# Expert, attention, expert on one core: TensorE's expert loop written out, the start and the tail of the routing reordered

## The chip, the core and the metric

The kernel runs on one core of a Trainium2 chip. The metric is the device time of one execution in microseconds. The kernel before takes 1129.76 us (median of three runs, 1128.05 to 1131.62).

## What is computed

The input x is 8 x 512 tokens of 256 values. Three residual steps follow each other, each behind a layer norm without weights:

```python
x = x + 0.5 * ffn(layernorm(x))     # mixture of experts, top 2 of 8
x = x + attn(layernorm(x))          # fixed keys and values, 1024 of them
x = x + 0.5 * ffn(layernorm(x))     # the same experts again
```

The ffn takes softmax(x Wg), picks the best two of E = 8 experts for each token, gives each expert at most CAP = 1280 slots in order of the tokens (all first choices ahead of all second ones), computes gelu(a) * g with [a, g] = x W_in and F = 512, multiplies by W_out, and adds the two results of a token weighted by their normed gates. The attention computes g = gelu(x K^T), scales each row by sqrt(1024) / |g| and multiplies by V.

## The kernel before

**Layout.** The 4096 tokens are T = 32 tiles of 128, in CH = 8 chunks of CT = 4 tiles. x stays in SBUF. All matmuls that matter run as three products of a high and a low part (PRODUCTS, line 57): a weight, a slot or a key is split into HI, a rounded copy, and LO, the rest (value minus HI). HI is a copy on ScalarE, LO a subtraction on VectorE or GpSimd.

**Prologue (0 to 98.7 us), the routing of layer 0.** For each chunk: norm_first (line 1121, VectorE: statistics), power_b (line 352, GpSimd: the -0.5th power), norm_b (line 767, ScalarE: xn), xn_transposes (line 533, TensorE) and xnT_copy (line 754, ScalarE), router_logits (line 544, TensorE, into bank RT), route_choose (line 917, VectorE: best two, one-hot marks and their running sums), place (line 552, TensorE: ranks within an expert), route_place (line 975, VectorE: slot number, marks for the table; it ends with mark, line 943), code_partitions (line 792, ScalarE), marks (line 560, TensorE: the table of which token sits in which slot) and add_table (line 962, VectorE). ScalarE's order in the loop over r (lines 833 to 847) is xnT_copy(r, 0), norm_b(r + 1), code_partitions(r - 2), xnT_copy(r, 1), from r = 5 on also the HI copy of one of the four pieces of expert 0's weights. norm_b(r) for r >= XN = 4 writes a buffer of xn again and first waits (lines 770 to 773) until SyncE's store of chunk r - 4 to normed_tokens has landed. GpSimd's loop (lines 492 to 503) holds power_b(c + 3), then for chunks 0 to 3 a cast and a subtraction of a quarter of the attention's values (val), for chunks 4 to 7 the LO part of a weight piece (split, line 358). Ahead of that loop GpSimd starts four copies of x to token_sums from DRAM to DRAM (line 490). At chunk 2 TensorE also transposes the attention's keys (line 659), and VectorE makes their LO parts in chunks 4 to 7 (line 1147). route_rows (line 993) then turns the table into row numbers (rows_in at line 1003), and gates (line 1022) computes the gates.

**Expert layers.** Expert by expert, in chunks of SW = 256 slots (CPE = 5 for an expert, PAIR = 10 for a pair of experts, FT = 4 steps for a chunk). GpSimd gathers rows of normed_tokens by indirect DMA (load_slots, line 381, from a copy cur_in of the expert's rows_in), gathers and scatters token sums (lines 397 and 406); TensorE transposes the slots (line 584); ScalarE and VectorE split them (lines 803 and 1040); a step is front (12 matmuls, line 602), gelu on ScalarE, three operations on VectorE, and LAG = 2 steps later back (6 matmuls, line 615). The next expert's weights are split meanwhile. TensorE, ScalarE, VectorE, GpSimd and SyncE each run a hardware loop over the first three pairs (Fori, on TensorE line 624: STEPS = 40 steps an iteration) and have the fourth written out behind it. SyncE's load_weights (line 256) loads the next expert's w_raw piece by piece as each piece is split.

**Attention (484 to 706).** A step is one chunk of tokens against 128 keys: scores (line 679), gelu, HI copy and square on ScalarE, LO on VectorE, values three steps later (ALAG, line 695). The squares are summed on GpSimd (line 517). The routing of layer 1 runs along, two chunks behind: a chunk's sum of squares, its norm and addition to x (add_attention, line 1165) at steps 2 to 4 of the next chunk, its transposes, logits and place in the chunk after that, its marks one chunk later. So the loops run to CH + 2 or CH + 3, and the last three rounds hold no attention steps: this is the tail (706 to 750). There ScalarE copies all four weight pieces of expert 0 (line 891) and GpSimd splits them in one go (line 524), and xn_transposes has one bank, TP, for both halves.

## Time and profile before

| what | us |
|---|---|
| median of three runs | 1129.76 |
| the profiled execution, its own time | 1129.71 |
| its span | 1127.6 |
| TensorE busy, 7922 matmuls | 1024.2 (91%) |
| VectorE / ScalarE / GpSimd busy | 783.8 / 412.3 / 669.8 |
| prologue, to the first expert matmul | 98.74 |
| of it TensorE / VectorE busy | 55.91 / 74.56 |
| end of layer 0's matmuls to first scores | 471.2 to 486.7 |
| stretch of the tail, 706 to 750.45 | 44.45 |
| of it TensorE / VectorE busy | 16.22 / 29.04 |

The span runs from the first to the last instruction of the core; the rest of the execution's time lies around it. In a timeline row stand the start, the duration, the engine, the line of the kernel, the operation, what it writes and reads with the shapes, the count of merged instructions and, in brackets, how long the engine was idle before and what released it. "issue" means that nothing in the profile explains the wait.

### The profile page before, as it was taken

The numbers are of one execution on the slowest core, as the hardware profiler recorded it, in microseconds if no ns is written. First come the engines' busy times: TensorE is split into PE (matmuls) and PEld (weight loads), VectorE is DVE, ScalarE is ACT, GpSimd is POOL, SyncE is SP. The second block draws the span as 40 slices with busy tenths as digits, with TensorE's granted clock in tenths as the row PEclk, the third lists the DMA queues.
The fourth block names the chain that finished last, engine by engine and source line by source line (L and its number), as shares of the span: only waits on it lengthen the run. The fifth ranks groups of instructions, "written<-read, shape, count | busy, mean of one in ns | idle before, by whom it ended". The sixth has DMA issues, their size and how long they took to land. (4 is left out here: it accounts for less than half of the span.)

```text
span 1127.6 us, 22685 instructions
## 1 busy us (share of the span) xinstructions
PE 1024.2 (91%) x7922; PEld 992.5 (88%) x7922; DVE 783.8 (70%) x2350; ACT 412.3 (37%) x826; POOL 669.8 (59%) x698
## 2 busy tenths in 40 slices
PE   3865999999999999679999999459999999999996
PEld 3765999999899999669998889449999999999996
DVE  3996777677677786545566665666777787777764
ACT  3632322222222222166777776322222322222221
POOL 4425677676676776435444444346777776777764
PEclk9956999999999999889999999659999999999998
DMA  9424334333343322150111111134343243432220
GB/s 361 142 78 97 112 113 117 99 106 115 102 113 102 109 70 82 62 193 20 38 39 38 39 38 39 56 96 92 114 123 102 77 126 112 130 92 75 64 66 22
DMA packets 73734, 106.24 MB, mean 94 GB/s; under 512 B 21918, under 2 KB 54690, under 8 KB 73584
## 3 DMA queue, kind: packets, MB, share of 16 engines
q0 software_dynamic: 23680, 56.62, 17.9%
q1 hardware_dynamic: 49968, 48.45, 13.8%
q8 instruction: 57, 0.93, 0.3%
q14 instruction: 29, 0.24, 0.1%
HBM read 81.98 MB, written 37.95 MB: 106 GB/s over the span
## 5 line engine op out<-in xcount | busy, mean ns | idle before, releaser
L602 PE MATMUL bank<-xT,w_hl 128*128 128x256 f32 x3840 | 522.7, 286 | 6.5 <-issue 3.7
L602 PEld LDWEIGHTS bank<-xT,w_hl 128*128 128x128 f32 x3840 | 486.2, 193 | 7.7 <-issue 4.1
L808 ACT ACTIVATE act<-bank 128x256 f32<-128x256 f32 x320 | 122.9, 384 | 534.5 <-PE bank L602 534.5
L615 PE MATMUL bank<-w_hl,m_ring 128*128 128x256 f32 x1920 | 283.4, 283 | 4.6 <-DVE m_ring L1073 2.6
L615 PEld LDWEIGHTS bank<-w_hl,m_ring 128*128 128x128 f32 x1920 | 253.2, 192 | 6.2 <-DVE m_ring L1073 3.6
L1069 DVE TENSOR_TENSOR act<-act,bank 128x256 f32<-128x256 f32 x320 | 133.8, 418 | 148.7 <-ACT act L808 148.1
L385 POOL DMA_INDIRECT slots<-normed_tokens,cur_in x160 | 162.1, 1013 | 72.0 <-issue 32.6
L1073 DVE TENSOR_TENSOR m_ring<-act,m_ring 128x256 fp32r<-128x256 f32 x320 | 137.1, 428 | 10.9
L517 POOL TENSOR_TENSOR sqsum<-sqsum,sq 128x512 f32<-128x512 f32 x56 | 72.5, 1296 | 110.2 <-ACT sq L877 110.0
L410 POOL DMA_INDIRECT token_sums<-slots,cur_out x80 | 86.0, 1075 | 46.7 <-issue 23.7
L1071 DVE CAST m_ring<-act 128x256 fp32r<-128x256 f32 x320 | 103.2, 322 | 11.0
L410 POOL DMA_INDIRECT out_x<-slots,cur_out x80 | 84.7, 1059 | 39.3 <-issue 21.2
L1185 DVE TENSOR_TENSOR w_hl<-act,w_hl 128x512 fp32r<-128x512 f32 x64 | 48.7, 761 | 83.5 <-ACT w_hl L868 83.5
L401 POOL DMA_INDIRECT slots<-out_x,cur_out x80 | 83.6, 1045 | 35.8 <-issue 24.1
L702 PEld LDWEIGHTS bank<-val,w_hl 128*128 128x128 f32 x768 | 100.3, 191 | 5.0
L401 POOL DMA_INDIRECT slots<-token_sums,cur_out x80 | 84.1, 1051 | 33.2 <-issue 25.0
L691 PE MATMUL bank<-w_hl,keyT 128*128 128x512 f32 x384 | 102.6, 404 | 0.7 <-ACT w_hl L852 0.7
L702 PE MATMUL bank<-val,w_hl 128*128 128x256 f32 x768 | 101.9, 283 | 0.0
L1088 DVE SCALAR_TENSOR_TENSOR slots<-bank,slot_gate,slots 128x256 f32<-128x256 f32 x160 | 69.5, 475 | 24.5 <-DMA slots<-out_x,cur_out 9.3
L691 PEld LDWEIGHTS bank<-w_hl,keyT 128*128 128x128 f32 x384 | 69.3, 192 | 13.0 <-ACT w_hl L852 1.1
L340 POOL TENSOR_TENSOR rstd<-var,neg_half 128x4 f32<-128x4 f32 x32 | 33.3, 1041 | 58.3 <-DVE var L915 51.5
L584 PE MATMUL bank<-ident,slots 128*128 128x128 f32 x320 | 49.8, 280 | 14.3 <-DMA slots<-normed_tokens,cur_in 7.6
(135 smaller groups left out, 990.5 us busy)
## 6 DMA issues: line engine op xcount, KB each, us to landing
normed_tokens<-xn SPq DMA_DIRECT2D x16, 516.0 KB, 3.7
w_raw<-in_L_ffn_W_in SPq DMA_DIRECT2D x32, 256.0 KB, 3.1
w_raw<-in_L_ffn_W_in SPq DMA_DIRECT2D x16, 384.0 KB, 3.1
w_raw<-in_L_ffn_W_out SPq DMA_DIRECT2D x16, 384.0 KB, 3.4
x<-in_L_attn_inputs SPq DMA_DIRECT2D x8, 512.0 KB, 7.6
out_x<-x SPq DMA_DIRECT2D x8, 512.0 KB, 2.9
x<-token_sums SPq DMA_DIRECT2D x7, 512.0 KB, 7.3
slots<-normed_tokens,cur_in POOLq DMA_INDIRECT x160, 3.5
```

The source lines that it names most:

```text
L385: nc.gpsimd.indirect_dma_start(out=slot_in[q % IN_BUFS][:, s, :], out_offset=None, in_=xnorm, in_offset=bass.IndirectOffsetOnAxis(ap=cur_i ...
L401: nc.gpsimd.indirect_dma_start(out=sum_rows[q % 2][:, s, :], out_offset=None, in_=sums[layer], in_offset=bass.IndirectOffsetOnAxis(ap=cur_ ...
L410: nc.gpsimd.indirect_dma_start(out=sums[layer], out_offset=bass.IndirectOffsetOnAxis(ap=cur_out[:, q // CPE, n:n + 1], axis=0), in_=sum_ro ...
L517: nc.gpsimd.tensor_tensor(sqsum[:, c % 2, :], sqsum[:, c % 2, :], sq[:, n % 2, :], ALU.add).then_inc(sq_added, 1)
L602: mm = nc.tensor.matmul(bank[s % 4][:, half * SW:(half + 1) * SW], w_in_hl[:, (q // CPE) % 2, a, kt, f0:f0 + P], xT[:, q % 2, c, kt, 0:SW] ...
L615: mm = nc.tensor.matmul(bank[4 + q % 2][:, sl * D:(sl + 1) * D], m_ring[:, s % 4, a, sl * P:(sl + 1) * P], w_out_hl[:, q // CPE, c, ft, :] ...
L691: mm = nc.tensor.matmul(bank[n % 2][:], keyT[:, a, kt, st * P:(st + 1) * P], aT[:, c % 2, b, kt, :], start=(m == 0 and kt == 0), stop=(m = ...
L702: mm = nc.tensor.matmul(bank[2 + 2 * (c % 2) + t // 2][:, (t % 2) * D:(t % 2 + 1) * D], ring[:, n % RING, a, t * P:(t + 1) * P], val[:, b, ...
L808: nc.scalar.activation(m_act[:, s % 4, :], bank[s % 4][:, 0:SW], ACT.Gelu).then_inc(gelu_done, 1)
L1069: nc.vector.tensor_tensor(h, h, bank[s % 4][:, SW:2 * SW], ALU.mult).then_inc(hid_done, 1)
L1071: nc.vector.tensor_copy(m_ring[:, s % 4, HI, :], h).then_inc(hid_hi, 1)
L1073: nc.vector.tensor_tensor(m_ring[:, s % 4, LO, :], h, m_ring[:, s % 4, HI, :].bitcast(F32), ALU.subtract).then_inc(hid_ready, 1)
```

## The change

Seven edits go together.

1. TensorE's loop over pairs of experts is a Python loop: the 40 steps of each of the first three pairs are written out, with constants in the waits. The other engines keep their loops.
2. Prologue, VectorE and GpSimd: norm_first of chunks 0 to 5 (EARLY = 6) runs ahead of the first route_choose, instead of 0 to 2; each chunk has statistics of its own (kind_of), so the wait for xn_ready goes. The two one-hot comparisons of a chunk are one.
3. Prologue, TensorE and ScalarE: router_logits(0) comes ahead of chunk 1's transposes; the first two tiles of router_logits(c + 1) come ahead of place(c), the other two where the whole stood. norm_b(r + 1) comes ahead of xnT_copy(r, 0).
4. The values: HI on ScalarE and LO on VectorE in the steps of layer 0's last expert, no longer on GpSimd in the prologue.
5. The first expert's weights of both layers: pieces 0 and 1 are split on GpSimd, pieces 2 and 3 on VectorE (split_first), between route_rows and gates. SyncE waits for all four before it loads expert 1.
6. The first four chunks of slots are gathered straight from rows_in (load_first); the copy to cur_in comes after.
7. The tail is written out behind the loop of 8 chunks: the last values, then the routing of chunks 13 to 15 in an order of its own, with more banks (bank 2 for the second half of the transposes, bank 3 for the last sum of squares and totals, banks 0 and 1 for marks and place).

The diff, cut to its core:

```diff
+def load_first(q):
+    for s in range(SL):
+        n = q * SL + s
+        nc.gpsimd.indirect_dma_start(
+            out=slot_in[q][:, s, :], out_offset=None, in_=xnorm,
+            in_offset=bass.IndirectOffsetOnAxis(ap=rows_in[:, n:n + 1], axis=0)).then_inc(slot_loaded[q], 16)
...
 # GpSimd, prologue
-                if c < 4:
...
-                    link(nc.gpsimd.tensor_copy(val[:, HI, st, :], raw))
-                    nc.gpsimd.tensor_tensor(val[:, LO, st, :], raw, val[:, HI, st, :].bitcast(F32), ALU.subtract).then_inc(val_ready, 1)
-                else:
-                    split(0, 0, c - 4)
-            pool.wait_ge(val_ready, 4)
+                if c >= 4:
+                    if c < 6:
+                        split(0, 0, c - 4)
...
 # GpSimd, behind the attention loop
+            split(0, E, 0)
+            power_norm(CH - 1)
+            split(0, E, 1)
+            power_b(2 * CH - 1)
...
 # TensorE, experts
-                with pe.Fori(0, NPAIR - 1) as i:
+                for i in range(NPAIR - 1):
...
 # TensorE, prologue
+                if r == 0:
+                    router_logits(0)
-            router_logits(0)
             for c in range(CH):
+                if c + 1 < CH:
+                    pe.wait_ge(logits_read, c + 1)
+                    router_logits(c + 1, range(CT // 2))
                 if c >= 1:
                     pe.wait_ge(marks_ready, c)
                 place(c, bank[5])
...
-                        router_logits(c + 1)
+                        router_logits(c + 1, range(CT // 2, CT))
...
 # TensorE, behind the attention loop
+            for n in range(ATT_STEPS - ALAG, ATT_STEPS):
+                values(n)
+            pe.wait_ge(att_added, CH - 1)
+            sum_squares(CH - 1)
+            xn_transposes(2 * CH - 2, 0, tp_free)
+            xn_transposes(2 * CH - 2, 1, (att_added, CH - 1))
+            pe.wait_ge(agelu_done, ATT_STEPS)
+            marks(2 * CH - 3, bank[0])
+            pe.wait_ge(msq_ready, CH)
+            router_logits(2 * CH - 2)
+            place(2 * CH - 2, bank[1])
+            xn_transposes(2 * CH - 1, 0, (xnT_ready, KT * (2 * CH - 2) + 1))
+            xn_transposes(2 * CH - 1, 1, (xnT_ready, KT * (2 * CH - 2) + 2))
+            router_logits(2 * CH - 1)
+            pe.wait_ge(table_added, 2 * CH - 2)
+            marks(2 * CH - 2, bank[0])
+            pe.wait_ge(marks_ready, 2 * CH - 1)
+            place(2 * CH - 1, bank[1])
+            totals(1, bank[3])
+            pe.wait_ge(table_added, 2 * CH - 1)
+            marks(2 * CH - 1, bank[0])
...
 # ScalarE, prologue
             for r in range(2, CH + 2):
+                if r + 1 < CH:
+                    norm_b(r + 1)
                 if r < CH:
                     xnT_copy(r, 0)
-                if r + 1 < CH:
-                    norm_b(r + 1)
                 code_partitions(r - 2)
...
 # ScalarE, behind the attention loop
+            for m in range(2):
+                act_e.wait_ge(w_loaded[m], 16 * PIECE_DMAS[m] * (E + 1))
+                weights_hi(0, m)
+            norm_b(2 * CH - 2)
+            code_partitions(2 * CH - 3)
+            for kt in range(KT):
+                xnT_copy(2 * CH - 2, kt)
+            for m in range(2, PIECES):
...
+                weights_hi(0, m)
+            norm_b(2 * CH - 1)
+            code_partitions(2 * CH - 2)
+            for kt in range(KT):
+                xnT_copy(2 * CH - 1, kt)
+            code_partitions(2 * CH - 1)
...
 # VectorE
+            def split_first(layer):
+                for m in range(2, PIECES):
...
+                    nc.vector.tensor_tensor(w_hl[:, 0, LO, cols], w_raw[:, cols], w_hl[:, 0, HI, cols].bitcast(F32),
+                                            ALU.subtract).then_inc(w_split, 1)
...
-            for c in range(3):
+            for c in range(EARLY):
                 norm_first(c)
             dve.wait_ge(pool_const, 1)
             for c in range(CH):
                 route_choose(c)
-                if c + 3 < CH:
-                    norm_first(c + 3)
+                if c + EARLY < CH:
+                    norm_first(c + EARLY)
...
             route_rows(0, RT, bank[4])
+            split_first(0)
             gates(0)
...
 # VectorE, behind the attention loop
+            mean_square(CH - 1)
+            add_table(2 * CH - 3, bank[0])
+            attention_norm(CH - 1)
+            route_choose(2 * CH - 2)
+            route_place(2 * CH - 2, bank[1])
+            add_table(2 * CH - 2, bank[0])
+            route_choose(2 * CH - 1)
+            route_place(2 * CH - 1, bank[1])
+            route_rows(1, bank[3], bank[0])
+            split_first(1)
             gates(1)
```

mean_square and attention_norm hold what stood at steps 3 and 4 of the loop before (scaling the sum of squares; add_attention, statistics and norm of a chunk).

## Rows read from the trace of the kernel before

**Rows 1.** Windows, layer 1: stretch, length, busy PE, PEld, DVE, ACT, POOL; clock, DMA, GB/s.

```profile
840.00:1020.00 180.00, 180.00 (x1511) 180.00 (x1510) 137.51 (x355) 51.71 (x116) 129.01 (x133) 1.00 0.36 107
```

**Rows 2.** TensorE's timeline at the two turns of layer 0's loop.

```profile
197.64 1.67 PE L602 MATMUL bank<-xT,w_hl 128*128 128x256 f32 x12 [1.92 <-issue]
...
200.87 0.51 PE L615 MATMUL bank<-w_hl,m_ring 128*128 128x256 f32 x3 [1.20 <-issue]
...
291.71 1.66 PE L602 MATMUL bank<-xT,w_hl 128*128 128x256 f32 x12 [1.80 <-issue]
...
294.52 0.52 PE L615 MATMUL bank<-w_hl,m_ring 128*128 128x256 f32 x3 [0.79 <-issue]
```

**Rows 3.** DMA queues, packets and MB, 98.7 to 196, then 197.6 to 291.7.

```profile
q8 instruction: 8, 0.13, 0.5%
...
q8 instruction: 9, 0.15, 0.7%
```

**Rows 4.** VectorE's timeline in the prologue: logits read (L921), route_place starts (L978).

```profile
22.59 0.19 DVE L921 COPY logits<-bank 128x32 f32<-128x32 f32 x1 [11.13 <-PE bank L548]
...
42.52 0.22 DVE L978 TENSOR_TENSOR picked<-bank,onehot 128x64 f32<-128x64 f32 x1
...
69.61 0.23 DVE L978 TENSOR_TENSOR picked<-bank,onehot 128x64 f32<-128x64 f32 x1
...
73.77 0.19 DVE L921 COPY logits<-bank 128x32 f32<-128x32 f32 x1 [0.45 <-PE bank L548]
...
76.55 0.23 DVE L978 TENSOR_TENSOR picked<-bank,onehot 128x64 f32<-128x64 f32 x1
...
84.12 0.23 DVE L978 TENSOR_TENSOR picked<-bank,onehot 128x64 f32<-128x64 f32 x1
```

**Rows 5.** First stores, DMA queues from 19 to 30, ScalarE and TensorE behind.

```profile
14.76 17.14 SPq L242 DMA_DIRECT2D normed_tokens<-xn  x4
...
normed_tokens<-xn SPq DMA_DIRECT2D x1, 516.0 KB, 20.6
...
q0 software_dynamic: 112, 4.19, 103.3%
...
36.67 2.08 ACT L763 ACTIVATE xn<-x,shift,rstd 128x256 f32<-128x256 f32 x4 [2.51 <-POOL shift L347]
...
45.91 3.59 PE L659 MATMUL bank<-ident,w_raw 128*128 128x128 f32 x16
...
46.84 0.56 ACT L758 COPY xnT<-bank 128x512 f32<-128x512 f32 x1
```

**Rows 6.** VectorE's weight split (group by line) and its first slots_lo of both layers.

```profile
L1048 DVE TENSOR_TENSOR w_hl<-w_raw,w_hl 128x768 fp32r<-128x768 f32 x56 | 53.3, 951 | 0.0
...
97.99 0.69 DVE L1040 TENSOR_TENSOR xT<-bank,xT 128x512 fp32r<-128x512 f32 x1 [1.99 <-ACT xT L803]
...
749.70 0.69 DVE L1040 TENSOR_TENSOR xT<-bank,xT 128x512 fp32r<-128x512 f32 x1 [0.94 <-ACT xT L803]
```

**Rows 7.** Timeline of the tail and of layer 1's first wait.

```profile
712.85 1.66 DVE L1167 SCALAR_TENSOR_TENSOR x<-bank,rstd,x 128x256 f32<-128x256 f32 x4 [1.13 <-POOL rstd L340]
...
716.55 0.18 DVE L921 COPY logits<-bank 128x32 f32<-128x32 f32 x1
...
717.96 7.15 POOL L363 TENSOR_TENSOR w_hl<-w_raw,w_hl 128x768 fp32r<-128x768 f32 x4
...
721.64 1.85 DVE L939 TENSOR_TENSOR_SCAN prefix<-carry_mask,onehot 128x80 bf16<-128x80 bf16 x1
...
727.55 1.33 PE L568 MATMUL bank<-slots 128*128 128x160 bf16 x8 [2.81 <-DVE slots L957]
...
730.51 3.55 PE L548 MATMUL bank<-wg,xnT 128*128 128x8 f32 x16 [0.77 <-ACT xnT L758]
...
742.86 0.20 DVE L1003 TENSOR_SCALAR rows_in<-sq 128x80 int32<-128x80 f32 x1
...
777.36 0.98 PE L615 MATMUL bank<-w_hl,m_ring 128*128 128x256 f32 x6 [1.32 <-DVE m_ring L1073]
```

More of the change, by code:

```diff
@@ L219, in lna_bank, with xnT_bank, sumsq_bank, kind_of @@
             return bank[4] if c == 0 and kt == 1 else TP
+        def xnT_bank(r, kt):
+            return bank[2] if r >= 2 * CH - 2 and kt == 1 else TP
+        def sumsq_bank(c):
+            return bank[3] if c == CH - 1 else RT
+        def kind_of(r):
+            return 1 + (r if r < CH else r % 2)
         def xn_slot(r):
@@ L263, in experts @@
             def experts(layer):
-                load_weights(1, PIECES * layer * E)
+                sp.wait_ge(w_split, PIECES * (layer * E + 1))
+                load_weights(1)
                 add_gates(layer)
@@ L454, in experts @@
                     pool.wait_ge(slot_stored[b], 32)
+                for q in range(4):
+                    load_first(q)
                 copy_rows(cur_in, rows_in, 0, 0)
-                pool.wait_ge(cur_ready, copies[0])
-                for q in range(4):
-                    load_slots(q)
                 pool.wait_ge(rows_ready, 4 * (layer + 1))
@@ L509, in _ @@
             power_a(1)
-            for c in range(CH + 3):
+            for c in range(CH):
                 for st in range(ST):
                     n = c * ST + st
-                    if st >= 1 and n < ATT_STEPS:
+                    if st >= 1:
                         pool.wait_ge(sq_done, n + 1)
@@ L729, in _ @@
                         marks(CH + c - 3, RT)
-                    if st == 2 and 1 <= c <= CH:
+                    if st == 2 and c >= 1:
                         if c >= 3:
@@ L790, in weights_hi, with values_hi @@
                 nc.scalar.copy(w_hl[:, b, HI, cols], w_raw[:, cols]).then_inc(w_hi, 1)
+            def values_hi(m):
+                if m == 0:
+                    act_e.wait_ge(val_loaded, 32)
+                nc.scalar.copy(val[:, HI, 2 * m:2 * m + 2, :], val_raw[m // 2][:, m % 2 * 2:m % 2 * 2 + 2, :]).then_inc(val_hi, 1)
             def code_partitions(g):
@@ L811, in front @@
                     b = q // CPE
+                    if ft == 0 and q % CPE and last and b == 1 and layer == 0:
+                        values_hi(q % CPE - 1)
                     if ft == 0 and q % CPE and not (last and b == 1):
@@ L856, in _ @@
                 lna_hi(0, kt)
-            for c in range(CH + 3):
+            act_e.wait_ge(val_ready, 4)
+            for c in range(CH):
                 for st in range(ST):
@@ L881, in _ @@
                         code_partitions(CH + c - 3)
-                    if st in (1, 2) and 2 <= c < CH + 2:
+                    if st in (1, 2) and c >= 2:
                         xnT_copy(CH + c - 2, st - 1)
@@ L1076, in front @@
                         slots_lo(i, q + 1)
+                    if ft == 0 and q % CPE and last and q >= CPE and layer == 0:
+                        values_lo(q % CPE - 1)
                     if ft == 0 and q % CPE and not (last and q >= CPE):
@@ L1177, in _, with mean_square, attention_norm @@
                 lna_lo(0, kt)
-            for c in range(CH + 2):
+            def mean_square(c):
+                dve.wait_ge(sumsq_done, c + 1)
+                nc.vector.tensor_scalar(var[:, ATT, :], sumsq_bank(c)[:, 128:128 + CT], 1.0 / S, None, ALU.mult).then_inc(msq_ready, 1)
+            def attention_norm(c):
+                dve.wait_ge(norm_ready, c + 1)
+                dve.wait_ge(av_done, ST * (c + 1))
+                for t in range(CT):
+                    ins = add_attention(c, t)
+                ins.then_inc(att_added, 1)
+                dve.wait_ge(att_added, c + 1)
+                for t in range(CT):
+                    ins = norm_stats(kind_of(CH + c), CT * c + t)
+                link(ins)
+                norm_var(kind_of(CH + c), varb_ready)
+            for c in range(CH):
                 stats_steps = {0: 0, 2: 1, 3: 2, 6: 3} if c else {2: 0, 3: 1, 4: 2, 6: 3}
```

125 lines of the change are left out of this document (53 added, 72 removed).

## The prediction

> **What bounds the kernel now.** I read the stretches of the windows view first, then TensorE's timeline with the idle time in front of each piece, then the same stretch for all engines where TensorE stands idle. In the body of an expert layer TensorE is busy without a gap: 180.00 of 180.00 us [rows 1], and attention between 484 and 706 us is almost as full. So nothing that VectorE, ScalarE or GpSimd do in there matters, and a gain can only come from four places where TensorE waits: the prologue up to its first expert matmul at 98.7, the loop turns of layer 0, the seam between the layers (471 to 487, which the change leaves alone), and the tail of attention from 706 to about 750.
>
> The loop turns are the stretches "idle before ... issue" in front of L602 and L615: 1.92 and 1.20 at the first turn of layer 0, 1.80 and 0.79 at the second [rows 2]. No engine released them. The DMA lines of the same stretches show a queue called instruction: 8 packets in layer 0's first pass, 9 in its second [rows 3]. The same two turns fall inside rows 1 for layer 1, and there is no gap there at all. In the prologue VectorE is the busiest engine, with a hole of 11.13 us until the first router logits [rows 4]. In the tail GpSimd splits the first expert's weights for 7.15 us, four times 1.8, and three small VectorE operations beside it, of which the last stands in the rows, are stretched to 1.7 to 1.9 each (1.85 for the last) [rows 7], where a small one of 64 elements takes 0.22 [rows 4]: the one shown ends with the third split. So GpSimd's split holds VectorE up.
>
> **TensorE's loop written out.** It removes 1.92 + 1.20 + 1.80 + 0.79 = 5.7 us from layer 0 [rows 2]. In layer 1 it removes nothing, as there is no gap to remove [rows 1]. What it adds is instructions to fetch: layer 1 would fetch some 8 pieces a pass, as layer 0's first pass does without a gap in front of any matmul [rows 3]. I take 0 for that, bounded above by the 1.20 to 1.92 that a late piece cost at a turn. Gain 5.7; the ends are 4.5 and 5.7.
>
> The Trainium skill (Runtime: NRT & Kernel Launch, section Instruction fetch mechanics) says that fetching runs ahead only in sequence, and that a taken branch out of the window in the engine's memory stalls until its page is fetched. By it each of the four turns would pay, and the gain would be about twice as large; for layer 1 the trace disagrees (180.00 of 180.00).
>
> **Prologue.** Three more norm_first move ahead of chunk 0's routing. They lie in the hole of 11.13 us [rows 4], so they cost nothing, and the loop over chunks loses them. The casts of val leave GpSimd for the steps of layer 0's last expert, where ScalarE and VectorE no longer split weights: nothing, since TensorE has no gap there; if that cover were gone, some 2.5 us of VectorE (four subtractions of 512 columns, beside 0.951 for 768 [rows 6]). Chunk 0's logits go ahead of chunk 1's transposes, and the first half of the next logits ahead of place. By itself this would start each chunk some 3 us earlier: two groups of transposes at 0.9 and two copies at 0.56 no longer stand ahead of the first logits [rows 5].
>
> But ScalarE's norm_b(r+1) now stands ahead of xnT_copy(r, 0), and norm_b(4) waits for the store of chunk 0. That store is issued at 14.76 and lands 20.6 later, at 35.4, since from 19 to 30 the DMA engines move the 4.19 MB of GpSimd's copies [rows 5]. In the kernel before nothing waited for it: norm_b(4) ran at 36.67, for another reason [rows 5]. Now the copy of chunk 3, the mark code of chunk 1 and through them TensorE are queued behind it: 35.4 + 2.08 (norm) + 0.56 (copy) + 0.9 (four transposes, a quarter of the 3.59 for sixteen) + 0.56 (copy) + 1.8 (half of the 3.55 of logits) + about 0.9 for place and the marks in between = 42.2 [rows 5, 7]. Before, route_place(2) started at 42.52 [rows 4]. So the early start is lost: gain 0.3 up to there.
>
> From chunk 2 to 3 TensorE sets the pace: sixteen key transposes 3.59, two groups of transposes 1.8, logits 3.5, marks 1.3, place 0.3, together 10.5 at the lower rate [rows 5, 7]; the last third may run at the full clock, so I take 9.6. After that VectorE sets it. Its period without norm_first is in the trace: route_place(5) at 69.61 to route_place(6) at 76.55 is 6.94, of which 0.45 is waiting for logits that now come earlier: 6.5 [rows 4]. Four such periods are 26.0. So route_place(7) starts at 42.2 + 9.6 + 26.0 = 77.8 instead of 84.12 [rows 4]: 6.3. Two of the four splits stay on GpSimd inside this loop; each can hold a VectorE operation for 0 to 1.6 (1.85 less its own 0.2, rows 7). I take half, 1.6 for both: 4.7.
>
> Behind the last chunk load_first drops the copy of rows_in and the wait for it (about 1 us), but two splits now stand on VectorE ahead of gates, 2 x 0.951, while VectorE had 1.99 idle ahead of its first slots_lo [rows 6]. So VectorE, not the slot loads, is late next, and the start of the matmuls keeps its distance from rows_in. Prologue: 4.7; the ends are 0 and 9.3 (6.3 with both holds missed, and 3 more if the store were not felt).
>
> **Tail.** TensorE now runs the last values, the sum of squares, chunk 14's transposes into two banks and marks(13) in one go. add_attention of the last chunk, at 712.85 before, then starts when marks(13) is added to the table; I put that at 711.0, from L1167's place in the queue, 1.9 earlier, with ends 0 and 3. The split of 7.15 no longer lies beside route_choose(14). That ran from 716.55 to 723.49, 6.9, where the same routine takes 2.3 (2.78 from 73.77 to 76.55, less the 0.5 of add_table): 4.6 gained [rows 4, 7]. From there to the logits of chunk 15 at 730.51 were 7.0. Its second transposes no longer wait for the first copy (0.9 and the 0.77 that TensorE waited for it), and marks(14), 1.33, no longer stand ahead of them: 2.4 [rows 5, 7]. One wait is new: marks(14) now come behind logits(15), and VectorE's add_table(14) is queued ahead of route_choose(15), so that choice waits for 1.33 of marks and 0.5 of table: -1.8. Sum 1.9 + 4.6 + 2.4 - 1.8 = 7.1, and rows_in moves from 742.86 to 735.8 [rows 7].
>
> Here VectorE had only 0.94 idle ahead of slots_lo, and gets 1.90 of splits: -1.0 [rows 6]. The slot loads, which start the chain of gates, stores and sums that ends in the wait of 1.32 at 777.36, come the full 7.1 earlier and TensorE only 6.1, so 1.0 of that wait goes [rows 7]. Tail: 7.1; ends 4.5 and 9.5.
>
> **Sum.** 5.7 + 4.7 + 7.1 = 17.5. The profiled execution took 1129.71, 0.05 from the median of the three runs: 1129.71 - 17.5 = 1112.2.
>
> **Rivals.**
> 1. The store is not felt: it lands earlier, or TensorE catches up at the full clock. Prologue 4.7 + 3, time 1109.2. For it: the order of queued transfers is only known from one trace. Against: nothing ahead of it in the queues changes. 0.17.
> 2. The turns stay, so that the change doesn't do this part: the gaps come from the stream of instructions and not from the branch. Time 1117.9. Against: in layer 0 both gaps come at a turn, and 8 packets pass without one. 0.07.
> 3. Every turn pays, in layer 1 too, as by the rule above: 5.7 more, 1106.5. Rows 1 show no gap to gain. 0.02.
> 4. The holds hit both times, the keys cost 10.5 and the tail gains only 4.5: prologue 4.7 - 1.6 - 0.9 = 2.2, and 1129.71 - 5.7 - 2.2 - 4.5 = 1117.3. 0.08.
> 5. Slower: the straight code makes TensorE wait at the edge of fetched pieces. There are about 8 a pass [rows 3], 48 in the six passes written out. At the 1.20 of a second gap [rows 2] that is 58 us, and 1170. It turns the forecast round from 17.5 / 48 = 0.36 us a piece. Against: the first pass of layer 0 takes 8 pieces without a gap. 0.03.
>
> **How the numbers follow.** The forecast has 0.60, the rivals 0.37, and 0.03 is left for no change, by losses that I don't see. The low end takes the upper ends of prologue and tail (5.7 + 9.3 + 9.5 = 24.5), the high end the lower ones with a little gain in the prologue (5.7 + 0 + 4.5 = 10.2): 1105.2 to 1119.5. It leaves out rival 5 and some of the corners. About 0.3% is what a measurement of this kernel can tell from no change. Only rival 5 is slower, 0.03; no change 0.02; faster 0.95.
>
> **What would show it.** TensorE's timeline without idle "issue" in front of L602 or its new line near 197 and 291; instruction packets all through layer 1. In the prologue a wait of ScalarE before the norm of chunk 4 that ends at 35.4, released by a DMA; route_place(3) no earlier than before, and from there 6.5 a chunk. The first expert matmul near 94. In the tail no operation of route_choose over 0.5, VectorE waiting for marks(14), and both splits on VectorE between rows_in and the gates. Wrong would be: chunk 3 earlier by 3 us or more, a gap in layer 1, or a tail stretched by the wait for marks(14).

## The result, and the profile after

The kernel after the change takes 1117.14 us (median of 4 runs, 1116.08 to 1117.96), the kernel before beside it 1130.69 (4 runs): a ratio of 0.9881, with a 95% interval of 0.9863 to 0.9899. It is 13.5 us faster, where 17.5 were forecast (1112.2); 1117.1 lies inside the range of 1105.2 to 1119.5. Of all the runs below, one (of pe_loop_64_later, 1691.54 us) came at a mean granted clock of 0.56 where the others have 0.94 to 0.96, and its kernel's ratio leaves it out.

The profiled execution of after took 1117.96 us, its span is 1116.1, 11.5 less than the 1127.6 of before. To place those 11.5 us, compare the starts that only one thing can move: the first expert matmul, the end of layer 0, the first scores, the first expert matmul of layer 1. TensorE's timeline of before (start, length, idle before and who ended it):

```profile
98.74 1.65 PE L602 MATMUL bank<-xT,w_hl 128*128 128x256 f32 x6 [1.40 <-DVE xT L1040]
...
470.25 0.97 PE L615 MATMUL bank<-w_hl,m_ring 128*128 128x256 f32 x6 [0.46 <-DVE m_ring L1073]
...
486.67 7.14 PE L691 MATMUL bank<-w_hl,keyT 128*128 128x512 f32 x24 [0.68 <-ACT w_hl L852]
...
750.45 2.93 PE L602 MATMUL bank<-xT,w_hl 128*128 128x256 f32 x12 [1.40 <-DVE xT L1040]
```

and the same pieces after (L602 has become L621, L615 L634, L691 L714), with the two new waits of layer 1 at the end:

```profile
94.64 1.65 PE L621 MATMUL bank<-xT,w_hl 128*128 128x256 f32 x6 [2.57 <-DVE xT L1103]
...
460.41 0.98 PE L634 MATMUL bank<-w_hl,m_ring 128*128 128x256 f32 x6 [0.56 <-DVE m_ring L1136]
...
476.88 8.48 PE L714 MATMUL bank<-w_hl,keyT 128*128 128x512 f32 x24 [0.68 <-ACT w_hl L899]
...
734.15 2.93 PE L621 MATMUL bank<-xT,w_hl 128*128 128x256 f32 x12 [2.40 <-DVE xT L1103]
...
839.57 0.98 PE L634 MATMUL bank<-w_hl,m_ring 128*128 128x256 f32 x6 [3.29 <-DVE m_ring L1136]
...
933.11 1.46 PE L634 MATMUL bank<-w_hl,m_ring 128*128 128x256 f32 x6 [2.59 <-DVE m_ring L1136]
```

| stretch | before | after | gain | forecast |
|---|---|---|---|---|
| start to first expert matmul | 98.74 | 94.64 | 4.1 | 4.7 |
| from there to the last matmuls of layer 0 | 371.51 | 365.77 | 5.7 | 5.7 |
| from there to the first scores | 16.42 | 16.47 | -0.05 | 0 |
| scores to the first expert matmul of layer 1 | 263.78 | 257.27 | 6.5 | 6.1 |
| from there to the end | 377.15 | 381.95 | -4.8 | +1.0 |

The first four lines came out close to the forecast. The last was forecast as a gain and is a loss: 5.88 us of TensorE waiting for VectorE at 839.57 and 933.11, where the layer-1 stretch of before had not a gap [rows 1]. The waits that VectorE had caused there before, the 1.32 at 777.36 [rows 7] and two smaller ones behind it, are gone.

What VectorE did then, in its timeline at the first of the two:

```profile
831.98 0.87 DVE L1153 SCALAR_TENSOR_TENSOR slots<-bank,slot_gate,slots 128x256 f32<-128x256 f32 x2
838.30 0.42 DVE L1132 TENSOR_TENSOR act<-act,bank 128x256 f32<-128x256 f32 x1 [5.45 <-issue]
838.76 0.29 DVE L1134 CAST m_ring<-act 128x256 fp32r<-128x256 f32 x1
839.09 0.43 DVE L1136 TENSOR_TENSOR m_ring<-act,m_ring 128x256 fp32r<-128x256 f32 x1
...
931.84 0.42 DVE L1132 TENSOR_TENSOR act<-act,bank 128x256 f32<-128x256 f32 x1 [4.62 <-ACT act L853]
```

It stands still for 5.45 us for nothing that the profile shows ("issue"), between the last step of one turn of its loop over pairs and the first of the next. At 931.84 it is 4.62 us; there the profile names ScalarE, but ScalarE's activation for that step ran at 926.24 and ended at 926.62. TensorE has work in hand for the first 2.2 us of the first stall (5.45 less 3.29), and then waits. The DMA queues of after from 830 to 842 us (packets, MB, share):

```profile
q14 instruction: 3, 0.02, 0.7%
q8 instruction: 1, 0.02, 0.6%
```

and the two instruction queues over the whole span, on the page of before and then on that of after:

```profile
q8 instruction: 57, 0.93, 0.3%
q14 instruction: 29, 0.24, 0.1%
...
q8 instruction: 63, 1.03, 0.4%
q14 instruction: 39, 0.32, 0.1%
```

### The profile page after: what moved, and what is told of

It reads as the page before. It is cut to its first block, busy times and chain, and to the rows that moved or that the text cites. A ratio compares the mean times of both kernels' runs of the same rounds, so it can differ in the third digit from the quotient of the medians.

```text
span 1116.1 us, 22334 instructions
## 1 busy us (share of the span) xinstructions
PE 1023.9 (92%) x7922; PEld 993.9 (89%) x7922; DVE 775.4 (69%) x2342; ACT 413.8 (37%) x830; POOL 663.1 (59%) x686
## 4 chain that ended last, share of the span: by engine, by line
PE 81%; DVE 5%; DMA 2%; issue 1%; ACT 1%; POOL 1%; POOLq 0%; SPq 0%; DVEq 0%
PE bank L621 40%; PE bank L634 20%; PE bank L714 7%; PE bank L727 7%; PE bank L603 3%; PE bank L566 1%; PE bank L587 1%; DMA normed_tokens<-half_gate 1%; DMA slots<-normed_tokens,rows_in 1%; PE bank L699 1%; PE bank L736 1%; PE bank L557 1%; DVE idx L984 0%; DVE w_hl L1270 0%; ACT w_hl L916 0%
## 5 line engine op out<-in xcount | busy, mean ns | idle before, releaser
L621 PE MATMUL bank<-xT,w_hl 128*128 128x256 f32 x3840 | 523.3, 286 | 5.0 <-DVE xT L1103 5.0
L621 PEld LDWEIGHTS bank<-xT,w_hl 128*128 128x128 f32 x3840 | 487.0, 193 | 5.8 <-DVE xT L1103 5.8
L634 PE MATMUL bank<-w_hl,m_ring 128*128 128x256 f32 x1920 | 283.6, 284 | 6.9 <-DVE m_ring L1136 6.9
L634 PEld LDWEIGHTS bank<-w_hl,m_ring 128*128 128x128 f32 x1920 | 253.6, 192 | 8.1 <-DVE m_ring L1136 8.1
L409 POOL DMA_INDIRECT slots<-normed_tokens,cur_in x144 | 149.0, 1035 | 66.2 <-issue 27.8
L1270 DVE TENSOR_TENSOR w_hl<-act,w_hl 128x512 fp32r<-128x512 f32 x64 | 44.2, 691 | 88.5 <-ACT w_hl L916 88.5
L425 POOL DMA_INDIRECT slots<-token_sums,cur_out x80 | 86.5, 1081 | 30.9 <-issue 23.9
L714 PE MATMUL bank<-w_hl,keyT 128*128 128x512 f32 x384 | 104.0, 408 | 0.7 <-ACT w_hl L899 0.7
L714 PEld LDWEIGHTS bank<-w_hl,keyT 128*128 128x128 f32 x384 | 70.2, 195 | 13.4 <-ACT w_hl L899 1.1
L803 ACT ACTIVATE xn<-x,shift,rstd 128x256 f32<-128x256 f32 x94 | 48.7, 591 | 36.9 <-POOL shift L363 26.4
```

The source lines that it names most:

```text
L409: nc.gpsimd.indirect_dma_start(out=slot_in[q % IN_BUFS][:, s, :], out_offset=None, in_=xnorm, in_offset=bass.IndirectOffsetOnAxis(ap=cur_i ...
L425: nc.gpsimd.indirect_dma_start(out=sum_rows[q % 2][:, s, :], out_offset=None, in_=sums[layer], in_offset=bass.IndirectOffsetOnAxis(ap=cur_ ...
L621: mm = nc.tensor.matmul(bank[s % 4][:, half * SW:(half + 1) * SW], w_in_hl[:, (q // CPE) % 2, a, kt, f0:f0 + P], xT[:, q % 2, c, kt, 0:SW] ...
L634: mm = nc.tensor.matmul(bank[4 + q % 2][:, sl * D:(sl + 1) * D], m_ring[:, s % 4, a, sl * P:(sl + 1) * P], w_out_hl[:, q // CPE, c, ft, :] ...
L714: mm = nc.tensor.matmul(bank[n % 2][:], keyT[:, a, kt, st * P:(st + 1) * P], aT[:, c % 2, b, kt, :], start=(m == 0 and kt == 0), stop=(m = ...
```

## Experiments

Three questions: what makes VectorE stall in layer 1; whether TensorE's old gaps have the same cause; and what the prologue and the tail are worth part by part. Ratios are to the kernel before, timed beside each kernel, so after itself stands at 0.9881 (0.9863 to 0.9899).

**VectorE's loop written out as well.**

```diff
-                with dve.Fori(0, NPAIR - 1) as i:
+                for i in range(NPAIR - 1):
```

> The kernel after the change, with VectorE's loop over pairs of experts written out as well. Theory A (the two new TensorE waits in layer 1, 3.29 us at 839.57 and 2.59 us at 933.11, come from VectorE's own turn of its loop, where it stands still for 5.45 and 4.62 us): both waits and VectorE's idle ahead of them go, and the time falls by about 5.9 us, from 1117.1 to about 1111.3. Rival B (VectorE is late there for another reason, such as ScalarE's half of the activation or a PSUM bank): the waits stay, and the time stays within 1.5 us of 1117.1. Rival C (instructions without a loop cost VectorE stalls of their own): new idle of VectorE elsewhere in the loop of layer 0 or layer 1, and a time above 1117.

1112.75 us (5 runs), ratio 0.9849 (0.9824 to 0.9874). The waits at the turns are gone from layer 1. But the median is 4.4 us lower and not 5.9, with an interval that still meets that of after, and its timeline of TensorE has waits elsewhere:

```profile
121.47 0.98 PE L634 MATMUL bank<-w_hl,m_ring 128*128 128x256 f32 x6 [1.10 <-DVE m_ring L1136]
...
272.62 0.98 PE L634 MATMUL bank<-w_hl,m_ring 128*128 128x256 f32 x6 [1.12 <-DVE m_ring L1136]
...
763.53 0.98 PE L634 MATMUL bank<-w_hl,m_ring 128*128 128x256 f32 x6 [1.09 <-DVE m_ring L1136]
```

In front of the first of them VectorE waits for a gather of token sums (3.83 us ahead of its accumulation at 119.43, ended by that DMA). A wait of this kind, some 26 us behind the first expert matmul of a layer (the first and the third of these lines), stands in most of these profiles with a size that differs: 0.17 in layer 0 of after, 1.32 in layer 1 of before [rows 7]. So Theory A holds by the trace, and single profiles differ by a wait of 0 to 3 us that lies far from the turns.

**VectorE's loop kept, but 12 instructions later.** Is it the turn as such, or where the loop lies? The change took instructions out ahead of VectorE's loop of layer 1. The trace of before has 3065 instructions of VectorE and that of after 3053. This kernel puts the 12 back, into an idle stretch at the seam between the layers:

```diff
+            for n in range(12):
+                nc.vector.memset(spare[:, n:n + 1], 0.0)
             norm_var_a(0, back_stats(0, range(CT)))
```

> The kernel after the change, with 12 one-column memsets of a scratch tile on VectorE between the last experts of layer 0 and the norms of the tail's first chunk, while VectorE is idle; nothing else differs. They put VectorE's loop of layer 1 at the same count of instructions from the program's start as in the kernel before, where it had no such stall. Theory A1 (whether the turn of the loop stalls depends on where the loop lies in VectorE's instruction stream): the two waits of 3.29 and 2.59 us shrink to below 0.5 us each and the time falls to about 1111.3 to 1112. Theory A2 (the turn of the loop stalls for a reason other than its place, such as how early the work ahead of it ran): the two waits stay, and the time is 1117 to 1118.

1112.90 us (6 runs), ratio 0.9866 (0.9834 to 0.9899). Both waits are gone with the loop still there, as the windows view shows (stretch, length, busy PE, PEld, DVE, ACT, POOL; clock, DMA, GB/s):

```profile
840.00:931.00 91.00, 91.00 (x765) 91.00 (x764) 69.26 (x179) 25.91 (x59) 63.82 (x64) 1.00 0.35 103
931.00:1020.00 89.00, 89.00 (x748) 89.00 (x748) 68.05 (x176) 24.78 (x56) 64.17 (x67) 1.00 0.39 105
```

and q14 is back at 29 packets on its page:

```profile
q14 instruction: 29, 0.24, 0.1%
```

Theory A1 holds. The median fell by 4.2 and not by 5.9, and again its interval meets that of after. Its profile shows a wait of 2.14 us for a gather of token sums in layer 0, where after had 0.17; that would make up the difference, but one profile does not show it for the median.

**The same with 128 memsets.** A place is only the cause if shifting by a whole piece brings the stall back.

```diff
-            for n in range(12):
+            for n in range(128):
```

> As dve_loop_12_later, with 128 one-column memsets in that place instead of 12. Theory A1 (the turn of VectorE's loop fetches again where the loop lies badly in pieces of the program; instruction packets of VectorE's queue are 8 KB, 0.24 MB in 29 of them in the kernel before, so a shift by a whole number of pieces changes nothing; 128 instructions are taken to be one piece, an estimate from 8 KB at 64 bytes each): the two waits of about 3 us at the second and third turn of layer 1 come back, the instruction queue of VectorE moves 39 packets again and not 29, and the time is 1116 to 1119. Rival A3 (any further instructions ahead of the loop, or any later start of it, take the stall away): no waits over 0.5 us, 29 packets, 1112.5 to 1114.

1116.31 us (4 runs), ratio 0.9899 (0.9865 to 0.9933). The waits are back, smaller, and q14 moves 40 packets: the 39 of after and one for the 128 memsets, which makes them one piece of 8 KB.

```profile
q14 instruction: 40, 0.33, 0.1%
...
837.20 0.98 PE L635 MATMUL bank<-w_hl,m_ring 128*128 128x256 f32 x6 [1.70 <-DVE m_ring L1137]
...
930.02 0.98 PE L635 MATMUL bank<-w_hl,m_ring 128*128 128x256 f32 x6 [1.87 <-DVE m_ring L1137]
```

Rival A3 falls. The intervals of the two shifted kernels overlap, so it is the waits and the packets that tell them apart, not the time.

**TensorE's loop alone.** The kernel before, with nothing but TensorE's loop written out.

```diff
-                with pe.Fori(0, NPAIR - 1) as i:
+                for i in range(NPAIR - 1):
```

> The kernel before, with TensorE's loop over pairs of experts written out and nothing else changed. Prediction's step: the four gaps of 1.92, 1.20, 1.80 and 0.79 us at the turns of layer 0 go, 5.7 us, and no VectorE stall appears in layer 1, as VectorE's stream is that of before: 1130.7 - 5.7 = 1125.0. Rival B (the written-out matmuls of layer 1 themselves bring the 3.29 and 2.59 us waits, as they ask for instructions all the time): the gaps of layer 0 go, the waits of layer 1 appear, 1130.7 - 5.7 + 5.9 = 1130.9. Rival C (the gaps come from the prologue's state and stay): 1130.7.

1125.07 us (12 runs), ratio 0.9955 (0.9937 to 0.9973): 5.0 us less than the 1130.03 beside it. The gaps of layer 0 are gone, no wait comes at the turns of layer 1, and q14 moves 29 packets. So the written-out matmuls do not bring VectorE's stall; the instructions that the other parts of the change took from VectorE's stream do. A wait for the token sums (0.92 in layer 0, where before had none) takes part of the 5.7 in this profile.

**TensorE's loop kept, but 64 instructions later.** If VectorE's stall is one of place, TensorE's old gaps may be one too: the same loop fetched 9 packets a turn in layer 0 [rows 3] and none between 850 and 945 us in layer 1, where it had no gap [rows 1].

```diff
             pe.wait_ge(pool_const, 1)
+            for n in range(32):
+                nc.tensor.matmul(TP[:, 0:1], ones[:], ones[:, 0:1], start=True, stop=True)
             pe.wait_ge(wg_loaded, 16)
```

> The kernel before, TensorE's loops kept, with 32 matmuls of one column on TensorE at the start of the prologue, while it waits for the first normed tokens at 10.84 us: 64 instructions (a weight load and a matmul each) that shift both of its loops. TensorE's instruction packets are 16 KB (0.93 MB in 57), so 64 instructions of 64 bytes, an estimate, are a quarter of a piece. Theory P (TensorE's turns too stall by where the loop lies in the pieces: 18 packets in the pass of layer 0 after the first, none in that of layer 1, with the same instructions in both): the four gaps of layer 0 (1.92, 1.20, 1.80 and 0.79 us) go, the queue moves about 39 or 40 packets and not 57, layer 1 stays without a gap, and the time falls by about 5 us, 1124 to 1126. Rival Q (the gaps of layer 0 come from what else goes on in layer 0, such as its DMA traffic, or from its being the first pass): the gaps and the 57 packets stay, 1129 to 1131.

1126.05 us (median of 10, beside 1129.65), ratio 0.9962 (0.9944 to 0.998). The kernel before, its loops kept, with 32 idle-time matmuls added, has TensorE full at the turns of both layers, in the windows view:

```profile
220.00:310.00 90.00, 90.00 (x757) 90.00 (x756) 68.91 (x178) 25.58 (x58) 64.54 (x66) 1.00 0.38 107
...
850.00:950.00 100.00, 100.00 (x840) 100.00 (x839) 76.04 (x195) 28.62 (x65) 70.23 (x73) 1.00 0.35 105
```

On its page q8 moves

```profile
q8 instruction: 39, 0.64, 0.2%
```

39 packets and not 57: the 18 of the two bad turns are gone. Theory P holds. The median is 3.6 us lower and not 5.7; its profile has waits for the token sums of 1.01 and 2.37, where before had 1.32 alone.

**And 256 instructions later.** 128 of these matmuls in place of the 32, one whole piece of TensorE's code.

> The kernel before with 128 such matmuls of one column instead of 32: a shift by one whole piece. Theory P: the four gaps in layer 0 stay or come back, some 5.7 us in all, with 57 or 58 packets, and the time is that of before or up to 2 us more, if the matmuls outlast the idle start. Rival R (any shift takes the gaps away): no gaps, 1124 to 1126.

1134.77 us (10 runs), ratio 1.003 (1.0005 to 1.0055). The four gaps are back, 8.2 us together, at the two turns of layer 0 alone, with 58 packets of q8 (0.95 MB) on the page, the 57 of before and one for the added instructions. That line of the page, and TensorE's timeline:

```profile
q8 instruction: 58, 0.95, 0.4%
...
200.98 1.67 PE L602 MATMUL bank<-xT,w_hl 128*128 128x256 f32 x12 [3.33 <-issue]
204.79 0.51 PE L615 MATMUL bank<-w_hl,m_ring 128*128 128x256 f32 x3 [1.77 <-issue]
295.57 1.66 PE L602 MATMUL bank<-xT,w_hl 128*128 128x256 f32 x12 [1.74 <-issue]
298.93 0.52 PE L615 MATMUL bank<-w_hl,m_ring 128*128 128x256 f32 x3 [1.34 <-issue]
```

They do not delay the prologue's start: the first transposes come at 10.84 us, as before. So Theory P holds here too and Rival R falls. The time missed the theory: up to 2 us more than before were expected, and the median is 5.1 more. In this profile, 7.7 longer than that of before, larger gaps at the same two turns (2.5) and waits for the token sums of 1.19 and 3.29 in place of 1.32 make up most of the difference. Why a stall at the same turn costs 5.7 in one profile and 8.2 in another was not tried.

**The store in the prologue.** The prediction took 2 to 3 us off the prologue's gain because ScalarE would wait for the store of the normed tokens, itself late behind GpSimd's copies of x [rows 5]. ScalarE's timeline of after shows that wait, and TensorE's what it does there:

```profile
37.42 2.08 ACT L803 ACTIVATE xn<-x,shift,rstd 128x256 f32<-128x256 f32 x4 [10.59 <-DMA normed_tokens<-xn]
```

```profile
40.02 1.12 PE L557 MATMUL bank<-ident,xn 128*128 128x128 f32 x4 [8.54 <-ACT act L798]
```

This kernel moves the copies behind the sixth chunk's power in the loop over chunks:

```diff
-            for n in range(4):
-                pool.dma_start(sums[0][n * part:(n + 1) * part, :].rearrange("(a r) d -> a (r d)", a=P),
-                               x_flat[n * part:(n + 1) * part, :].rearrange("(a r) d -> a (r d)", a=P)).then_inc(slot_stored[n % 2], 16)
             for c in range(CH):
                 if c + 3 < CH:
                     power_b(c + 3)
+                if c == 4:
+                    for n in range(4):
+                        pool.dma_start(sums[0][n * part:(n + 1) * part, :].rearrange("(a r) d -> a (r d)", a=P),
+                                       x_flat[n * part:(n + 1) * part, :].rearrange("(a r) d -> a (r d)", a=P)).then_inc(slot_stored[n % 2], 16)
```

> The kernel after the change, with GpSimd's four copies of x to the sums in DRAM (4.19 MB moved between 19 and 30 us) issued behind the sixth chunk's power in the prologue instead of ahead of its loop. Theory (ScalarE's 10.59 us wait for the store of the normed tokens at 37.42 us is that store standing in the DMA queues behind the copies): that wait shrinks to below 1.5 us, the routing of the third chunk, at 44.01 us, comes 4 to 8 us earlier, and the first expert matmul, at 94.64 us, 2 to 4 us earlier: 1113 to 1115. Rival 1 (the wait is the store's own latency and its queue's order): wait and time stay within 1 us. Rival 2 (the wait goes, but the prologue is bound further on, by VectorE's splits ahead of the first matmul): the wait goes, the first matmul moves by less than 1 us, 1116.5 to 1117.5.

1115.15 us (6 runs), ratio 0.9859 (0.9831 to 0.9887). ScalarE's norm runs at 33.99 with no wait, as the store of the first chunk lands 8.1 us after its issue, where it took 21.2 in after; and the first expert matmul comes at 87.82, 6.8 us before that of after; that is more than the theory's 2 to 4.

```profile
33.99 2.08 ACT L804 ACTIVATE xn<-x,shift,rstd 128x256 f32<-128x256 f32 x4
```

Of the 6.8 us, 3.3 are left at the first scores (473.61 beside 476.88) and 4.05 at the first matmul of layer 1 (730.10 beside 734.15): 1.6 went to the wait for the token sums (1.76 beside 0.17), 1.4 to a longer wait for ScalarE at the seam (14.20 beside 12.84). The two waits at VectorE's turns are still there, 1.80 and 3.35, with 39 packets of q14.

**ScalarE's old order in the prologue.** After, with a chunk's first copy ahead of the next chunk's norm again.

```diff
             for r in range(2, CH + 2):
-                if r + 1 < CH:
-                    norm_b(r + 1)
                 if r < CH:
                     xnT_copy(r, 0)
+                if r + 1 < CH:
+                    norm_b(r + 1)
```

> The kernel after the change, with ScalarE's order in the prologue as before: the first half of a chunk's transposed copy ahead of the next chunk's norm. Theory (in the order of after, ScalarE's norm at 37.42 us waits 10.59 us for a store, and the copy of the third chunk's transpose behind it keeps TensorE waiting 8.54 us): that copy is freed, the third chunk's routing (44.01 us) comes 5 to 8 us earlier, but the fourth chunk still waits for the store; the first matmul moves from 94.64 to 91.5 to 93.5 us, 1114 to 1116. Rival 1 (the fourth chunk takes over the wait, and everything behind it starts as in the kernel after): first matmul within 0.7 us, 1116.5 to 1117.5. Rival 2 (without the early norms each later chunk is late as well): first matmul later by 1 us or more, 1118 or more.

1115.81 us (4 runs), ratio 0.9882 (0.9851 to 0.9913): not to be told from after. ScalarE's wait for the store is 4.60 and not 10.59, as the copy runs ahead of it, but its norm still starts at 36.52; the third chunk's routing comes at 42.51 in place of 44.01, and the first expert matmul at 93.62, 1.0 earlier. The theory's 5 to 8 us for the third chunk did not come, and the first matmul lies between its range and Rival 1's: the store holds the next chunk as well, so the order of these two is worth 1 us while the store is late.

**The tail's splits alone.** The kernel before, with its four splits in the tail on VectorE, behind the routing of the rows.

```diff
-                    if st == 1 and c == CH + 1:
-                        for m in range(PIECES):
-                            split(0, E, m)
...
             route_rows(1, bank[0], RT)
+            for m in range(PIECES):
+                cols = slice(m * WP, (m + 1) * WP)
+                dve.wait_ge(w_hi, E * PIECES + (m + 1))
+                nc.vector.tensor_tensor(w_hl[:, 0, LO, cols], w_raw[:, cols], w_hl[:, 0, HI, cols].bitcast(F32),
+                                        ALU.subtract).then_inc(w_split, 1)
             gates(1)
```

> The kernel before, with one thing changed: in the tail the four weight splits of layer 1's first expert run on VectorE behind the routing of the rows instead of on GpSimd. Theory (GpSimd's four splits at 717.96 us hold VectorE's small instructions, so that those of lines 934 to 939 take up to 1.85 us each instead of some 0.2): these holds go, the fourteenth chunk's routing comes 4 to 5 us earlier, but VectorE's own splits (4 x 0.95 us) stand ahead of the gates and the first matmul, less the 0.94 us that it waited there: the first matmul of layer 1 comes 1 to 2 us earlier, about 1128.5 to 1129.5. Rival 1 (the long spans are VectorE's own and not GpSimd's doing): the long instructions stay, and the splits cost about 3 us, 1133. Rival 2 (the tail is bound by TensorE and ScalarE between the two last chunks): holds gone, first matmul 2 to 3 us later, 1132 to 1133.

1122.33 us (10 runs), ratio 0.9957 (0.9935 to 0.9978). VectorE's operation of 1.85 us [rows 7] now takes 0.33, and its four splits lie behind the routing:

```profile
721.38 0.33 DVE L936 TENSOR_TENSOR_SCAN prefix<-carry_mask,onehot 128x80 bf16<-128x80 bf16 x1
...
743.81 3.56 DVE L1218 TENSOR_TENSOR w_hl<-w_raw,w_hl 128x768 fp32r<-128x768 f32 x4
```

From the first scores to the first expert matmul of layer 1 it takes 261.54 us (489.01 to 750.55) beside 263.78: 2.2 gained, a little over the 1 to 2 expected, although TensorE now waits 3.63 and not 1.40 for VectorE ahead of that matmul. The holds are GpSimd's doing. The median fell by more than the 2.2. In the profile, layer 1 is shorter as well (374.45 from that matmul to the end, beside 377.15), without the 1.32 for the token sums; but this execution took 1126.72, and why six of the ten runs took 1121.5 to 1122.4 stays open.

**What remains, put together.** After, with three edits: the copies of x later, the 12 memsets, and the tail's two splits moved on VectorE from behind the routing of the rows into a wait that the change itself had made. VectorE's timeline of after shows that wait:

```profile
716.75 0.49 DVE L1026 TENSOR_TENSOR table<-table,bank 128x320 f32<-128x320 f32 x1 [5.67 <-PE bank L587]
```

```diff
+            split_first(1)
             add_table(2 * CH - 2, bank[0])
...
             route_rows(1, bank[3], bank[0])
-            split_first(1)
             gates(1)
```

> Three edits to the kernel after the change together: the four copies of x behind the sixth chunk's power, the 12 memsets that shift VectorE's loop of layer 1, and VectorE's two splits of the tail moved from behind the routing of the rows into its idle 5.67 us ahead of the table's update at 716.75 us. Theory: the first takes 4.0 us off (the first matmul of layer 1 came at 730.10 and not 734.15 us), the second the 5.15 us of waits that are left in its layer 1, less some 1.0 that such runs lose elsewhere, and the third 1.0 us (the 2.40 us that TensorE waits for VectorE's part of the first tokens at 734.15 shrinks to about 1.4, where ScalarE's part is next): 1106 to 1109. Rival (the parts are not additive, the earlier start is lost at the gathers of the token sums): 1110 to 1113.

1104.46 us (6 runs), ratio 0.9786 (0.9758 to 0.9815): faster than both kernels, by 2.1% than before (1128.19 beside it). That is below the 1106 to 1109 expected from the parts, of which two were timed beside 1130.03. TensorE's timeline of it, the first expert matmuls of the two layers; the 2.40 in front of the second has become 1.40, as expected, and behind these two there is no wait over 0.6 us in either layer:

```profile
87.36 2.93 PE L623 MATMUL bank<-xT,w_hl 128*128 128x256 f32 x12 [2.58 <-DVE xT L1105]
...
726.70 2.93 PE L623 MATMUL bank<-xT,w_hl 128*128 128x256 f32 x12 [1.40 <-DVE xT L1105]
```

**The same with TensorE's loop as a loop.** The kernel above with the loop over pairs restored and the 32 matmuls of one column.

> The kernel copies_shift_split with TensorE's loop over pairs of experts back as a loop, and the 32 matmuls at its start that shift it by a quarter of a piece. Theory P (the loop costs TensorE nothing where it lies well, so writing it out is not what the gain needs): no gap of TensorE at its turns, and the time is that of copies_shift_split, 1102 to 1107. Rival (a turn costs TensorE something wherever it lies, some 1 us each): 1107 to 1111.

1106.28 us (6 runs), ratio 0.9798 (0.9773 to 0.9823), with TensorE full at all its turns and 39 packets of q8. That the loop is written out is not what the gain needs; the 1.8 us between the two lies within the intervals, and this profile has two waits for the token sums, 1.27 and 1.89.

## Where the prediction held, and where it failed

**TensorE's turns: the size right, the cause half seen.** 5.7 was forecast and 5.7 came, so Rival 2 (the turns stay) is out. The prediction read the gaps as the price of a turn that has to fetch, and took from rows 1 only that layer 1 had none. It did not ask why the same loop paid in one layer and not in the other. The runs give the answer: where the loop lies in the program. Straight code then fetched all through layer 1 without a stop of TensorE ("issue" nowhere over 0.5 in its layers), as the first pass of layer 0 had promised [rows 3], so Rival 5 is out as well. That pass took 6 packets (98 to 190 us in before), as a written-out one does (190 to 285 us in pe_loop_only), and not the 8 that the prediction read from rows 3: the other two came between 190 and 196 us, at the turn.

By the Trainium skill (Runtime: NRT & Kernel Launch, section Instruction fetch mechanics) a taken branch stalls where its target is outside the window held in the engine's memory. The trace agrees with that where a loop lies badly: 9 packets of q8 a turn for TensorE, 5 of q14 for VectorE. It does not agree with each turn paying, Rival 3: with the loop 64 instructions later TensorE moved one packet between 190 and 375 us and had no gap. The same section of the Trainium skill gives TensorE's instruction memory as 128 KiB; with packets of 16 KB that would be eight, and a turn of some 6 packets would fit, an estimate from that section. It would explain a loop that is held, as in layer 1 of before; no run here shows why a loop in another place is not.

**Prologue: 4.1 for 4.7.** The wait for the store came where it was put, and held the copy, the mark code and TensorE behind it. It ended at 37.4 rather than 35.4, as the store was issued at 16.14 and took 21.2, so the third chunk's routing started at 44.01 for the 42.2 of the forecast; the keys behind it took 8.2 and not the 9.6, so the fourth started at 52.17 for 51.8. Both splits on GpSimd then held VectorE (1.75 at 56.51 and 1.71 at 64.41 for an operation that takes 0.17 elsewhere): 3.1, where the sum has 1.6 for the two. The free periods behind were 6.4 and 6.3 for 6.5, and the eighth routing came at 80.05 for 79.4. So that the sum is off by 0.6 alone is in part luck: misses of opposite sign met in it. Rival 1 (the store is not felt, 3 us more) is out; with the copies out of its way the store was not felt and the prologue gave 6.8 more, not 3, so this term was the largest one that the change left lying.

**Tail: 6.5 for 6.1.** The rows came at 725.93 for 742.86, that is 7.1 sooner than the scores' 9.8 explain, the forecast's number. Its terms came out as 1.4 up to the choice of chunk 14 (1.9 forecast), 4.7 in that choice (4.6), 2.7 from there to the logits of chunk 15 (2.4; the three amounts named for it, 0.9, 0.77 and 1.33, add up to 3.0) and -1.6 from there to the choice of chunk 15 (-1.8). The splits that are left on GpSimd held one operation of VectorE for 1.70 us (at 695.91), the new wait for the marks came (5.67 at 716.75, in place of 4.69 for the logits of chunk 15 before), and both of VectorE's splits stood ahead of the gates. Rival 4 asked for less from prologue and tail together; its time came out, 1117.3 for 1117.1, but not by its mechanism: of its three conditions the holds came, but the keys cost 8.2 and not 10.5, and the tail's rows gained 7.1 and not 4.5.

**What failed is a sentence of the first part:** "So nothing that VectorE, ScalarE or GpSimd do in there matters". It read the full TensorE of layer 1 [rows 1] as a property of the layer. It was true with the slack that was there, and the change moved the code of these engines too. VectorE's loop came to lie where each turn fetches, stood still for 5.45 and 4.62 us, and TensorE lost 5.88: the forecast's 17.5 less 5.9 is 11.6, and the span fell by 11.5. The small rest cancels: -0.6 in the prologue, +0.4 in the tail, +0.1 in layer 1 beside the stall. The prediction named "a gap in layer 1" among the things that would prove it wrong, but looked for it in TensorE's written-out code, not in the loops that stayed. That 1117.1 still lies in the range is no proof of the mechanism: the range is made of the ends of prologue and tail, which came out near their middle, and its width took up a loss in layer 1 that it has no term for.

Open: why runs of one kernel spread over 5 us and more (copies_behind_keys has 1109.6 and 1116.3). The wait for the token sums, 0 to 3.3 us in these profiles, would be enough for much of it; that was not tried.

## What to carry to other kernels

When an edit adds or removes instructions, every loop behind them on that engine moves, and a loop that ran free may begin to fetch at each turn. Compare the packets of the instruction queues before and after: if they grow by more than the code did, some loop refetches, and a few dummy instructions in an idle stretch ahead of it can cure it as well as writing it out (1112.90 and 1112.75 us here). And read "no gap here" as slack of the kernel as it is: ask what the engine behind it could lose before it shows.

## What the runs showed of the hardware

- Whether a loop's turn stalls depended on where the loop starts, and a shift by one whole piece was no cure where a part of a piece was: on VectorE 12 instructions took the stall away and 128 left it (29 and 40 packets), on TensorE 64 took it away and 256 left it (39 and 58 packets).
- The instruction packets were 16 KB for TensorE's queue and 8 KB for VectorE's: 256 more instructions made one more packet of the one, 128 one more of the other.
- A turn in a bad place cost VectorE 3.9 to 5.5 us ahead of its first operation (after and dve_loop_128_later), of which TensorE had work for some 2.1; TensorE's own cost 2.6 to 5.1 in two gaps (before and pe_loop_256_later).
- While GpSimd split one piece of the weights (1.8 us), an operation of VectorE that takes 0.2 to 0.3 elsewhere took 1.7 to 1.9 (before at 721.64, after at 56.51, 64.41 and 695.91); with the splits moved off GpSimd the first of them took 0.33 (before_splits_moved).
- A store of 516 KB, issued at 14.76 us with 4.19 MB of copies from DRAM to DRAM moving from 19 to 30 us, landed 20.6 us after its issue (before; 21.2 in after); with the copies issued later it took 8.1 (copies_behind_keys).
